# First four chunks convolved from unsplit fp32, bias and P1 put into PSUM ahead of the sums, transposes out of PSUM, and another order of loads and work

### What is the reference?

```python
# x (128, 64, 1024), cond (128, 128), weight (64, 16, 9), base_W (1024, 1024), 28 experts of rank 8
y = conv1d(x, weight, padding=4, groups=4) + (cond @ c_weight.T)[:, :, None] + bias[None, :, None]
xf = y.reshape(-1, 1024)
top_vals, top_idx = top_k(xf @ gate_W.T, 2)
gate = zeros((N, 28)); gate[row, top_idx] += softmax(top_vals)
h = einsum('nd,erd->ner', xf, lora_A) * (gate * 2.0)[:, :, None]
out = x + xf @ base_W.T + einsum('ner,eor->no', h, lora_B)
```

### What was edited?

- Chunks 0 to 3 are convolved by plain fp32 matmuls from `x_raw` and `toep_raw` (2 matmuls each, not 6 of the fp32r kind); the splits of toep come later, for chunks 4 to 7.
- The bias of chunks 0 and 1 is added by VectorE; for all others ScalarE writes it into the PSUM bank ahead (`seed_bias`), the convolution accumulates on it, and the transpose reads PSUM. Four banks serve the convolutions.
- `product2` accumulates on P1 in its bank, so VectorE adds their sum once; ScalarE copies P1 out between the two, and writes it into `ps_x` (`seed_p1`) for `product6`.
- x_4 is loaded ahead of the side weights, x_7 to x_9 earlier, the residual later; TensorE does convolution 5 and side(1) ahead of the first product. The warm-up is 8 fp32r matmuls of 512 columns in place of 14 fp32 of 128. The lists of ScalarE and VectorE are written out anew.

```diff
...
@@ -49,24 +49,20 @@
 XCOLS = QUAD * PAD_BLOCKS
 HALF = HID // 2
 
-X_RAW = 4
-X_SLOTS = 3
-X_AHEAD = X_SLOTS
-Y_SLOTS = 4
-Y_TILES = 3
-CONV_BANKS = 3
-
-CONV_BANK = tuple(c % CONV_BANKS for c in range(CHUNKS - 1)) + (1,)
+X_RAW = 5
+X_HI = 3
+Y_TILES = 4
+CONV_BANKS = 4
+UNSPLIT = 4
+UNSEEDED = 2
 SIDE_PIECES = 2
 SIDE_STEPS = KSTEPS // SIDE_PIECES
-BIASED_BY_VECTOR = (1, 3, 5)
-WARM_UP = 14
...
@@ -313,29 +305,29 @@
             for g in range(GROUPS):
                 load_x(g)
                 load_toep(g)
+            load_x(4)
             load_side(0)
-            load_x(4)
             load_side(1)
             load_x(5)
             load_w(B11)
             load_x(6)
+            load_x(7)
             load_w(B21)
-            load_x(7)
+            load_x(8)
+            load_x(9)
+            sp.wait_ge(y_transposed, UNSEEDED)
             for quad in range(QUADS):
                 load_res("00", res00, quad)
-            load_x(8)
             load_w(B12)
-            load_x(9)
-            load_x(10)
             load_w(B22)
-            for chunk in range(11, CHUNKS):
+            for chunk in range(10, CHUNKS):
                 load_x(chunk)
 
             sp.wait_ge(conv_done, CHUNKS)
...
@@ -382,24 +374,35 @@
                                             start=True, stop=True)
                 last.then_inc(bias_made, 1)
 
+            def moving(v, slot, h):
+                return v[:, slot, :].rearrange("p (n b) -> p n b", n=QUAD)[:, :, h:h + BLOCKS]
+
             def convolve(chunk):
-                group, slot = chunk % GROUPS, chunk % X_SLOTS
-                if chunk < GROUPS:
+                group = chunk % GROUPS
+                start = chunk < UNSEEDED
+                if not start:
+                    pe.wait_ge(seeded, chunk - UNSEEDED + 1)
+                if chunk < UNSPLIT:
+                    pe.wait_ge(x_in[chunk], 16)
+                    pe.wait_ge(toep_in[group], 16)
+                    for h in range(2):
+                        last = nc.tensor.matmul(conv_bank(chunk), toep_raw[:, group, h * P:(h + 1) * P],
+                                                moving(x_raw, chunk, h), start=(start and h == 0), stop=(h == 1),
+                                                skip_group_check=True)
+                    last.then_inc(conv_done, 1)
+                    return
+                if chunk < UNSPLIT + GROUPS:
                     pe.wait_ge(toep_hi_ready, group + 1)
-                pe.wait_ge(x_hi_ready, chunk + 1)
-                if chunk >= CONV_BANKS:
-
-                    wait_biased(pe, max(c for c in range(chunk) if CONV_BANK[c] == CONV_BANK[chunk]))
-                pairs = (toep_hi, x_hi), (toep_lo, x_hi), (toep_hi, x_lo)
-                products = [(w, v, h) for w, v in pairs for h in range(2)]
-                for i, (w, v, h) in enumerate(products):
-                    if w is toep_lo and h == 0 and chunk < GROUPS:
+                pe.wait_ge(x_hi_ready, chunk - UNSPLIT + 1)
+                pairs = (toep_hi, x_hi, chunk % X_HI), (toep_lo, x_hi, chunk % X_HI), (toep_hi, x_lo, chunk % X_RAW)
+                products = [(w, v, slot, h) for w, v, slot in pairs for h in range(2)]
+                for i, (w, v, slot, h) in enumerate(products):
+                    if w is toep_lo and h == 0 and chunk < UNSPLIT + GROUPS:
                         pe.wait_ge(toep_lo_ready, group + 1)
                     if v is x_lo and h == 0:
-                        pe.wait_ge(x_lo_ready, chunk + 1)
-                    blocks = v[:, slot, :].rearrange("p (n b) -> p n b", n=QUAD)[:, :, h:h + BLOCKS]
-                    last = nc.tensor.matmul(conv_banks[CONV_BANK[chunk]], w[:, group, h * P:(h + 1) * P], blocks,
-                                            start=(i == 0), stop=(i == len(products) - 1))
+                        pe.wait_ge(x_lo_ready, chunk - UNSPLIT + 1)
+                    last = nc.tensor.matmul(conv_bank(chunk), w[:, group, h * P:(h + 1) * P], moving(v, slot, h),
+                                            start=False, stop=(i == len(products) - 1), skip_group_check=True)
                 last.then_inc(conv_done, 1)
 
             def side(tile):
@@ -448,14 +451,13 @@
             def product1(quad):
                 pe.wait_ge(y_lo_ready, GROUPS * quad + PAIR)
                 if quad >= 2:
-
-                    wait_biased(pe, max(c for c in range(CHUNKS) if CONV_BANK[c] == quad - 2))
-                base(ps_x[:, quad, :], 2 * (2 * quad % Y_TILES), M_B11, quad == 0, True, True).then_inc(p1_done, 1)
+                    pe.wait_ge(c11_added, quad - 1)
+                base(c11_bank(quad), 2 * (2 * quad % Y_TILES), M_B11, quad == 0, True, True).then_inc(p1_done, 1)
 
             def product2(quad):
-                if quad >= 1:
-                    pe.wait_ge(p2_added, quad)
-                base(ps_y[:, 2, :], 2 * (2 * quad % Y_TILES) + 1, M_B21, quad == 0, True, True).then_inc(p2_done, 1)
+
+                pe.wait_ge(p1_copied, quad + 1)
+                base(c11_bank(quad), 2 * (2 * quad % Y_TILES) + 1, M_B21, quad == 0, False, True).then_inc(p2_done, 1)
 
             def unit(k, bank, matrix, start, stop):
                 pe.wait_ge(a_lo_ready, k + 1)
@@ -463,7 +465,7 @@
                 last.then_inc(unit_done, 1)
 
             def product6(quad):
-                pe.wait_ge(p1_added, quad + 1)
...
@@ -524,25 +525,36 @@
                 lora(ps_x[:, quad, :], 2 * quad + 1, slice(BANK, 2 * BANK), False).then_inc(l22_done, 1)
 
             pe.wait_ge(ones_ready, 1)
-            for _ in range(WARM_UP):
-                nc.tensor.matmul(ps_y[:, 2, 0:P], ones[:, :], ones[:, :], start=True, stop=True)
+            for i in range(WARM_UP):
+                last = nc.tensor.matmul(ps_x[:, i % CONV_BANKS, :], ones[:, :],
+                                        ones[:, :].unsqueeze(1).to_broadcast([P, BANK // P, P]), start=True, stop=True)
+            last.then_inc(warmed, 1)
 
...
-            for chunk in range(1, 6):
+            for chunk in range(1, 5):
                 convolve(chunk)
             pe.wait_ge(consts_ready, 2)
-            for quad in range(QUADS):
+            side(0)
+            convolve(5)
+            side(1)
+            product1(0)
+            convolve(6)
+            product2(0)
+            convolve(7)
+            for quad in (1, 2):
                 side(2 * quad)
                 product1(quad)
-                if quad < QUADS - 1:
-                    convolve(6 + GROUPS * quad)
+                convolve(4 + GROUPS * quad)
                 product2(quad)
-                if quad < QUADS - 1:
-                    convolve(7 + GROUPS * quad)
+                convolve(5 + GROUPS * quad)
                 side(2 * quad + 1)
-                for chunk in range(8 + GROUPS * quad, min(10 + GROUPS * quad, CHUNKS)):
-                    convolve(chunk)
+                convolve(6 + GROUPS * quad)
+                convolve(7 + GROUPS * quad)
+            side(6)
+            product1(3)
+            product2(3)
+            side(7)
...
-                nc.scalar.activation(x_hi[:, chunk % X_SLOTS, :], x_raw[:, chunk % X_RAW, :], ACT.Copy
+                if chunk - X_HI >= UNSPLIT:
+                    act.wait_ge(conv_done, chunk - X_HI + 1)
+                nc.scalar.activation(x_hi[:, chunk % X_HI, :], x_raw[:, chunk % X_RAW, :], ACT.Copy
                                      ).then_inc(x_hi_ready, 1)
 
-            def add_bias(chunk):
-                act.wait_ge(conv_done, chunk + 1)
-                act.wait_ge(bias_ready, 1)
-                if chunk >= Y_SLOTS:
-                    act.wait_ge(y_transposed, chunk - Y_SLOTS + 1)
-                for n in range(QUAD):
-                    at = chunk // GROUPS * QUAD + n
-                    last = nc.scalar.activation(
-                        y_b[:, chunk % Y_SLOTS, :].rearrange("p (a n b) -> p a n b", a=B_HI, n=QUAD)[:, :, n, :],
-                        conv_banks[CONV_BANK[chunk]].rearrange("p (n a b) -> p n a b", a=B_HI, n=QUAD)[:, n, :, :],
-                        ACT.Identity, bias=bias[:, chunk % GROUPS, at:at + 1])
-                last.then_inc(biased_by_scalar, 1)
+            def seed_bias(chunk):
+                if chunk == UNSEEDED:
+                    act.wait_ge(warmed, 1)
+                    act.wait_ge(bias_ready, 1)
+                if chunk >= CONV_BANKS:
+                    act.wait_ge(y_transposed, chunk - CONV_BANKS + 1)
+                at = chunk // GROUPS * QUAD
+                nc.scalar.activation(conv_bank(chunk).rearrange("p (n b) -> p n b", n=QUAD),
+                                     bias[:, chunk % GROUPS, at:at + QUAD].unsqueeze(2).to_broadcast([P, QUAD, BLOCKS]),
+                                     ACT.Copy).then_inc(seeded, 1)
 
             def split_y(chunk):
                 tile = chunk // PAIR
@@ -601,6 +611,16 @@
```

(306 more changed lines are left out.)

51 lines of the change are left out of this document (2 added, 49 removed).

### Where does the old version spend its time?

How to read it: one execution, slowest core, us unless ns; L and a number is a source line. 1 busy time by engine, 2 the same in 40 slices (tenths; PEclk the granted TensorE clock), 3 DMA queues, 4 the chain that set the end, 5 groups by cost and what they waited for, 6 DMA issues and landing times.

```text
span 173.2 us, 2785 instructions; the slowest of 8 cores (171.4 to 173.2 us)
## 1 busy us (share of the span) xinstructions
PE 159.6 (92%) x790; PEld 133.1 (77%) x790; DVE 119.9 (69%) x230; ACT 69.8 (40%) x158; POOL 0.9 (1%) x8
## 2 busy tenths in 40 slices
PE   6984685939999999999999999999999999999993
PEld 6962373717998899889898888888888888888893
DVE  0356998763469699999999899998739782221121
ACT  3439655660582559045466444953011351000000
POOL 2000000000000000000000000000000000000000
PEclk9999999685999999999999999999999999999999
DMA  4999999961022000007815200004730411111111
GB/s 113 181 303 335 309 295 348 312 202 45 0 65 61 0 0 2 6 0 218 223 47 144 70 0 0 4 2 130 234 123 11 176 62 71 74 73 75 68 65 61
DMA packets 8927, 19.51 MB, mean 113 GB/s; under 512 B 1248, under 2 KB 2016, under 8 KB 8288
## 3 DMA queue, kind: packets, MB, share of 16 engines
q1 hardware_dynamic: 8624, 19.29, 36.1%
q10 hardware_dynamic: 288, 0.04, 0.2%
HBM read 15.13 MB, written 4.19 MB: 112 GB/s over the span
## 4 chain that ended last, share of the span: by engine, by line
PE 79%; DMA 10%; ACT 3%; issue 3%; DVE 2%; SPq 2%; DVEq 0%; ACTq 0%
PE ps_x L431 23%; PE ps_y L431 19%; PE ps_y L419 11%; PE ps_x L401 7%; PE ps_y L439 7%; PE ps_x L439 6%; DMA x_raw<-x_conv 5%; DMA toep_raw<-toep 5%; PE ps_y L401 2%; ACT y_b L586 2%; PE ps_y L510 1%; SPq L294 1%; PE ps_y L497 1%; PE ps_x L497 1%; DVE b_lo L774 1%
## 5 line engine op out<-in xcount | busy, mean ns | idle before, releaser
L431 PE MATMUL ps_x<-b_lo,a_hi 128*128 128x512 f32 x60 | 23.8, 397 | 1.1 <-DVE b_lo L774 1.1
L431 PE MATMUL ps_x<-b_hi,a_hi 128*128 128x512 f32 x60 | 23.7, 395 | 0.7 <-ACT b_hi L629 0.7
L431 PE MATMUL ps_x<-b_hi,a_lo 128*128 128x512 f32 x60 | 23.7, 395 | 0.0
L836 DVE TENSOR_TENSOR res<-ps_x,res 128x512 f32<-128x512 f32 x19 | 13.1, 690 | 13.6 <-PE ps_x L439 9.9
L431 PE MATMUL ps_y<-b_hi,a_hi 128*128 128x512 f32 x48 | 19.4, 403 | 1.8 <-ACT b_hi L629 1.8
L752 DVE STREAM_TRANSPOSE y_raw<-y_b 128x512 f32<-128x512 f32 x16 | 11.3, 709 | 13.0 <-ACT y_b L586 12.7
L576 ACT ACTIVATE x_hi<-x_raw 128x516 fp32r<-128x516 f32 x16 | 10.2, 638 | 25.0 <-PE ps_x L401 13.7
L431 PE MATMUL ps_y<-b_lo,a_hi 128*128 128x512 f32 x48 | 19.4, 404 | 0.9 <-DVE b_lo L774 0.9
L645 ACT ACTIVATE a_hi<-y_raw 128x512 fp32r<-128x512 f32 x20 | 11.8, 626 | 20.1 <-PE ps_y L431 15.9
L431 PE MATMUL ps_y<-b_hi,a_lo 128*128 128x512 f32 x48 | 19.2, 400 | 0.0
L836 DVE TENSOR_TENSOR res<-ps_y,res 128x512 f32<-128x512 f32 x16 | 11.0, 688 | 10.7 <-PE ps_y L439 9.7
(11 more groups left out here) (101 smaller groups left out, 281.6 us busy)
## 6 DMA issues: line engine op xcount, KB each, us to landing
x_raw<-x_conv SPq DMA_DIRECT2D x16, 258.0 KB, 7.2
w_raw<-w_main SPq DMA_DIRECT2D x4, 1024.0 KB, 12.3
res<-x_rows SPq DMA_DIRECT2D x16, 256.0 KB, 5.3
out_rows<-res SPq DMA_DIRECT2D x15, 256.0 KB, 2.0
ws_raw<-w_side SPq DMA_DIRECT2D x2, 504.0 KB, 8.4
lw_raw<-w_lora SPq DMA_DIRECT2D x1, 896.0 KB, 6.0
toep_raw<-toep SPq DMA_DIRECT2D x4, 128.0 KB, 6.0
out_rows<-res SPq DMA_DIRECT2D x2, 128.0 KB, 1.7
```

The source lines that it names most:

```text
L431: last = nc.tensor.matmul(bank, a[:, slot, step, :], b[:, matrix % 2, step, :], start=(start and step == 0 and i == 0), stop=(stop and ste ...
L836: nc.vector.tensor_tensor(res[:, quad, :], bank, res[:, quad, :], ALU.add).then_inc(done, 1)
```

### What were the times without the change?

| | |
|---|---|
| time, median of 3 | 174.68 us (174.24 to 175.06) |
| span of the profiled execution | 173.2 us (slowest core) |
| TensorE busy | 159.6 us, 92% |
| VectorE busy | 119.9 us, 69% |
| ScalarE busy | 69.8 us, 40% |
| TensorE idle in the first 45 us | 10.9 us |
| TensorE's waits over 0.5 us for another engine after 45 us | none |
| ScalarE's bias of one chunk, four passes | 1.15 us |
| DMA moved in the first 50 us | 10.86 MB |

### Faster or slower?

Run time went down by 1.5%.

The changed kernel takes 172.11 us (median of 4 runs, 171.16 to 172.73) beside 174.46 us of the kernel before (4 runs): ratio 0.985, 95% interval 0.980 to 0.989. It is faster, by 1.5%, where about 5% was forecast; 172.1 us lies above the range (162.5 to 170.5). Some executions are slow ones, in which cores of one die show a lower clock, and all medians here leave them out. The kernel before was run again beside the experiments (175.1 us, and 174.2 us beside the last one), so they are best compared by their ratios to it.

The account below looks back on a forecast made before the run. TensorE was taken as fed late early on, with VectorE's list setting the early end, then bound by matmul time: 34.5 + 128.0 + 2.5 = 165.0 us span, plus 1.5 us: 166.5, said as 166.0 us, range 162.5 to 170.5.

Parts of the forecast that it names:

- the time to be won lies ahead of the second product of quad 0: Early stage: TensorE is fed late until about 41 us, idling 10.9 of its first 45 us; afterwards pure matmul time.
- work taken ahead of the first product: Start of TensorE's work: side(1) and convolution 5 go ahead of the first product and fill the wait for weights.
- One fp32 chunk: First four chunks on TensorE: each costs about 1.9 us against 1.4 us, in mostly idle time.
- the end of the second product of quad 0: End of the early stage on TensorE: claimed to come at 34.5 us instead of 40.96 us.
- VectorE's list for what decides this end: VectorE up to B21's last split: some 33 entries at about 0.6 us, 20 to 22 us from near 10 us.
- what follows that product: After quad 0's second product: 132.2 us before, less 2.8 for side(1) and 1.4 for low-clock matmuls, 128.0 us.
- new stalls by ScalarE: After quad 0's second product: 2.5 us added because ScalarE copies and seeds P1 between products and seeds every bank.
- what the change takes off VectorE: VectorE's early work: splits of the first four chunks leave ScalarE and VectorE, and four adds leave VectorE.
- The strongest way to the other side: TensorE waits for P1's copy, seeds and fp32 chunks; clock falls, the lead of about 10 us is eaten: 175.7 us.

### Why was the prediction wrong?

**The main cause.** The change made the kernel faster because TensorE idles less in its first 45 us (5.2 us instead of 10.9 us), so that `product6`, the first product of the phase after the convolutions, starts 6.9 us earlier (84.28 us instead of 91.20); 4.4 us of that lead were given back because the new order of VectorE's list puts sums behind the last convolution that had stood among the convolutions. With VectorE's order alone changed, so that seven of the eight sums that stand there are done among the convolutions, the kernel took 166.7 us instead of 172.1 us, and the way from `product6` to TensorE's last matmul took 78.8 us instead of 83.7 us (79.4 us in the kernel before). That 166.7 us is close to the forecast of 166 us is partly luck: in the profile of that run the early stage ended 4 us later than the forecast had it, and the rest took 2 us less.

**What was right: the direction and the place.** The forecast said that the time to be won lies ahead of the second product of quad 0 and that work taken ahead of the first product fills the wait for the weights. The product ended at 36.55 us instead of 40.96 us, although side(1), the gate logits and rank-8 part of the second tile, was done before it too, and no matmul of the two products waited for a split any more. (Convolution 5, which the forecast also counts as moved, stood ahead of the first product in the kernel before as well.) One fp32 chunk was priced at 1.9 us of TensorE; it took 1.80 us. The Trainium skill (FP8 and Floating Point Precision, TensorE Precision Notes) says that true fp32 takes four passes through the array; the trace agrees nearly, with 0.90 us for an fp32 matmul of 512 columns beside 0.235 us for an fp32r one, 3.8 times.

**Which part gives the lead.** The kernel before with side(1) alone moved ahead of the first product took 173.2 us beside 175.1 us without that; side(1) then waited 2.5 us for its rows. The changed kernel with its first four chunks split again took 174.3 us, about 1.7 us more than the changed kernel by the ratios to the kernel before. So that order and the unsplit chunks are each worth something near two microseconds, with an uncertainty of about one. The seeded bias, the sum of P1 and P2 in PSUM, the transposes out of PSUM, the warm-up and the order of the loads were not tried alone, and their shares stay open.

**First miss: the end of the second product of quad 0, forecast 34.5 us, measured 36.55 us.** The forecast took VectorE's list for what decides this end, and let TensorE run at full clock. The list was finished with the splits of B21 at 33.9 us, and neither product waited for it; TensorE's own work was the longer way. TensorE had waited three times for the split weights of side(0), 3.1 us between 16 and 21 us, and its granted clock was 0.55 and 0.77 in the two stretches of 5 us from 20 to 30 us. Those are means over the two levels of 1.2 and 2.4 GHz; the end of side(0), convolution 5 and side(1) took 8.4 us from 21.2 to 29.6 us. With matmuls on constants put into those three waits the clock stayed at 1.00, the same work took 5.6 us, 2.8 us less, the product ended at 34.37 us, and the kernel took 170.4 us (1.3 us less by the ratios, not clear of noise). That 34.37 us is near the 34.5 us of the forecast is luck: there too TensorE's own work, and not VectorE's list, ends last. The Trainium skill (TensorE: Matmul & The Clock Gate, What's actually happening) describes the low level as the default that activity lifts; the filled waits agree with that.

**Second miss, and the larger: what follows that product, forecast as 128.0 us and 2.5 us of new stalls by ScalarE, measured 134.05 us.** It came out 6 us above the 128.0 us, and the waits in it were mainly for VectorE. ScalarE's copy of P1 cost one wait of 0.8 us. VectorE cost 2.2 us at the second gate transpose, 0.6 us at b_lo (the rest of a split weight block), 0.5 us at x_lo (the rest of a split input), and, on the slowest core, a low-clock stretch behind the gate wait: the transposes and the six matmuls after them took 3.9 us there, and 2.3 us on a core whose clock stayed up. The gate, b_lo and the low clock, 4.4 us, are the whole of the lead that was lost behind the start of `product6` on that core. With the seven sums done among the convolutions the same part of the run took 167.0 - 38.5 = 128.5 us. The forecast counted what the change takes off VectorE (four splits, four adds; its busy time did fall from 119.9 to 115.6 us) and never walked its list behind the last convolution. There eight sums over blocks for the later products now stand, four of weights (T3) and four of rows (S4), 5 us in all, of which only two stood there before; from the last convolution to the end of the second gate product VectorE needs 29.7 us instead of 26.2 us, while TensorE reaches the transpose in 27.8 us. Between 35 and 72 us, among the convolutions, VectorE waits 9.9 us for x_hi, so there was room.

**Why it is the list and not the transpose's place.** With the second gate transpose done one product later the kernel took 169.8 us: the 2.2 us wait was gone, and waits of 1.1 and 0.4 us for VectorE's a_lo (the rest of split rows) came up behind it. That gives about half of what moving the sums gave (2.6 and 5.7 us by the ratios).

The strongest way to the other side was that TensorE waits again and again for P1's copy, the seeds and the fp32 chunks, and that the clock falls in those waits. Waits and falls of the clock both came, but mostly elsewhere (0.8 us for P1's copy, 0.7 us for a seeded bank, the rest above), and the kernel stayed faster.

### What carries over to other kernels?

When a change makes the limiting engine faster in one stage, walk the other engines' fixed lists through the next stage: from the last event that both share, add up each list to the next meeting point. A total of busy time that falls (here by 4.3 us) says nothing if the order puts the work where it is scarce; idle gaps early and a list without gaps later on the same engine are a transfer waiting to be made. The Trainium skill (Perfetto Trace Analysis, Optimization Strategy) says that interleaving regimes whose most-contended engine differs can help; taking seven sums out of VectorE's busiest stretch into an idler one brought 172.1 us to 166.7 us, which agrees with it.

### What was not expected of the hardware?

- Waits of 0.98, 0.75 and 1.35 us within 5 us were followed by the low clock on seven of eight cores of the changed kernel (0.50 to 0.66 in the stretch from 20 to 25 us, 1.00 on the eighth), while a single wait of 2.2 us at the gate, on all eight, was followed by it on two only. The slowest core of the profile (170.6 us) was one of those two; the spans of the others were 167.1 to 169.6 us. With the three early waits filled, the same 2.2 us at the gate was followed by the low clock on four of the eight cores.
- A transpose by VectorE out of PSUM takes as long as one out of SBUF: 0.709 us mean in both kernels.
